# Transposing the softmax numerators of the keys: DMA transposes of f16 halves in place of TensorE transposes

## The chip, the cores and the metric

The kernel runs on one core of a Trainium2 chip. Its engines are TensorE (PE; PEld is its weight load), VectorE (DVE), ScalarE (ACT), GpSimd (POOL) and SyncE (SP), which issues every DMA of this kernel. The metric is the device time of one execution in microseconds (us), median of 3 runs.

## The reference, cut to what matters

`x` and `ctx_4096` are (16, 256, 2048) f32. Per batch element there is a linear cross-attention of 8 heads of 64 channels, then a LoRA mixture of 8 experts with top-2 gating.

```
qh = softmax(einsum('bcn,oc->bon', layernorm(x), Wq) over the 64 channels of a head) * 64**-0.5
kh = softmax(einsum('bcn,oc->bon', ctx, Wk) over n)            # n = 2048 columns
context = einsum('bhdn,bhen->bhde', kh, vh)                    # a sum over n
out = Wo @ einsum('bhde,bhdn->bhen', context, qh) + bo
x = x + out / norm(out) * g * sqrt(256)
x = x + sum over experts e of w_full[:, e] * (layernorm(x) @ lora_A[e].T @ lora_B[e].T)
```

The step at issue is the sum over n. TensorE sums over partitions, so the numerators exp(k - max), which are computed with their 512 channels on partitions (4 tiles of 128) and n along the free axis, must be turned so that n lies on partitions. Every f32 operand is held as a high and a low f16 half, and a product is three f16 matmuls (high x high, high x low, low x high).

## The kernel before, in words

One turn of `turns` (L233) handles batch element `a`, and beside it the second half of element `f`, the one before. There are 16 elements: a first turn with `a` alone, 15 with both (14 of them a hardware loop), and a last one with `f` alone. Each engine runs its own program in the order in which the code is written; semaphores join them.

A turn of PE (L974) has these parts:

- The K part. `k_tile(i)`, i = 0 to 15, makes channel tile j = i // 4, columns 512 * (i % 4), in a PSUM bank (6 matmuls). ACT copies it to `ke` (`k_copy`, L416), DVE takes its maximum (`max_k`, L579), and after four of them (nkm, L582) ACT takes the exponential of a row of 2048 in place (`exp_k`, L404; `kraw` is two slots of 2048 in `ke`). `ct_blocks` (L906) turns ctx itself, eight 128x128 blocks for every second i, and ACT copies them out (`ct_copy`, L421).
- The turning of the exponentials is `kt_blocks(kg)` (L933): 16 groups kg of four f32 128x128 transposes into PSUM. ACT writes the high half from there (`kt_high`, L411, 128x512) and DVE the low half (`kt_low`, L541, 128x512) into `kt`. The groups are dealt by hand: kg = 0 to 3 after `k_tile` 7 to 10 (KT_LAG), the rest by the table KT_AT. `kt` shares its memory `kq` with `qn`, the queries of the previous element.
- From i = 11 (MERGE_AT) on, eight steps u = 0 to 7 mix the remaining five `k_tile` with the mixture's first product of `f`: `z2_blocks` (L941, four f32 transposes), their halves on ACT (`z2_high`, L428) and DVE (`z2_low`), and two `project` (L963 to L970) per u. `z2_blocks(0)` needs both `z2_rows` (L632), which stand on DVE behind `max_k` 6 and 7; `z2_blocks(u+1)` waits for `z2_low(u)`.
- The product over n, 96 matmuls (the loop at L1026, `mac3` at L819 to L821, ps<-kq,ct_m), called here the KC product. It waits for all of `kt`.
- The Q part: queries, softmax, their transposes, the output tiles, and the second product of `f`.

SP's program for a turn loads the next ctx once `z1_split` is done (L289), stores the results of `f` (L296), loads `xres` (L307) and the next x (L263). No DMA is issued in the K part.

## Time and profile before

| | |
|---|---|
| median of 3 runs | 2614.78 us (2614.34 to 2619.84) |
| span of the profiled execution | 2613.2 us |
| PE busy | 2531.3 us, 97% of the span |
| DVE, ACT, POOL busy | 1792.7, 1526.1, 530.0 us |
| DMA share of 16 engines, queue of SP | 15.0% |

The span is the time from the first to the last instruction of the one profiled execution; the profile gives no device time of its own for that execution. The median lies 1.6 us above the span. Busy shares are averages over the whole span; PE's matmuls overlap, so that the time that one takes in the queue is read from the start of one to the start of the next.

### The profile page before, as it was taken

To read this page: it belongs to the slowest core of one execution; us is meant where nothing else is said; L and a number is where in the kernel's file an instruction comes from. 1 tells how busy PE (TensorE), PEld (TensorE's weight loads), DVE (VectorE), ACT (ScalarE), POOL (GpSimd) and SP (SyncE) were. 2 spreads that over 40 slices of the span, in tenths; PEclk is the share of its full clock that TensorE was granted. 3 is DMA by queue.
4 is the path that set the end of the run, shared out by engine and by line. 5 is a ranking of instruction groups with operands and counts; after the bars stand their busy time and mean duration, and the time that the engine had idled before them with its cause. 6 is when DMAs were issued, how large, how long until landed. Compare 5 with 4: busy or idle time off the path is not lost.

```text
span 2613.2 us, 42240 instructions
## 1 busy us (share of the span) xinstructions
PE 2531.3 (97%) x15296; PEld 1423.1 (54%) x15296; DVE 1792.7 (69%) x3445; ACT 1526.1 (58%) x3649; POOL 530.0 (20%) x432
## 2 busy tenths in 40 slices
PE   6899999999999999999999999999999999999988
PEld 3455555555555555555555555555555555555544
DVE  7866767677576766767667676775767667676662
ACT  7765647656465564655646575564665646656450
POOL 0221302223031220302213022130312203122130
PEclk8999999999999999999999999999999999999998
DMA  5101202012020120201112020120201202012010
GB/s 227 65 33 41 90 33 92 7 49 82 33 97 1 57 74 33 98 3 61 67 41 89 33 73 26 45 85 33 97 1 49 82 33 98 1 57 73 9 57 33
DMA packets 30071, 147.41 MB, mean 56 GB/s; under 512 B 3536, under 2 KB 3664, under 8 KB 21584
## 3 DMA queue, kind: packets, MB, share of 16 engines
q1 hardware_dynamic: 29904, 144.78, 15.0%
q8 instruction: 153, 2.51, 0.4%
q14 instruction: 14, 0.11, 0.0%
HBM read 111.22 MB, written 33.55 MB: 55 GB/s over the span
## 4 chain that ended last, share of the span: by engine, by line
issue 65%; POOL 16%; PE 14%; DVE 3%; ACT 1%; POOLq 0%; DMA 0%; DVEq 0%; ACTq 0%
POOL ke L341 9%; POOL xres L363 5%; PE ps L819 3%; PE ps L820 3%; PE ps L821 3%; POOL rno L357 1%; PE ps L969 1%; PE ps L963 1%; PE ps L964 1%; POOL rs L352 1%; PE tp L1092 1%; PE tp L933 0%; DVE kq L541 0%; PE tp L941 0%; DVE kmx L579 0%
## 5 line engine op out<-in xcount | busy, mean ns | idle before, releaser
L508 ACT ACTIVATE ke<-ps,nqm 128x64 f32<-128x64 f32 x2048 | 445.5, 338 | 79.0 <-DVE nqm L759 78.5
L341 POOL TENSOR_TENSOR ke<-ke,qrcp 128x512 f32<-128x512 f32 x256 | 286.1, 1118 | 842.7 <-DVE qrcp L770 842.7
L819 PE MATMUL ps<-kq,ct_m 128*128 128x512 f16 x1024 | 389.1, 380 | 9.5 <-DVE kq L541 7.6
L820 PE MATMUL ps<-kq,ct_m 128*128 128x512 f16 x1024 | 389.2, 380 | 0.0
L821 PE MATMUL ps<-kq,ct_m 128*128 128x512 f16 x1024 | 389.0, 380 | 0.0
L541 DVE SCALAR_TENSOR_TENSOR kq<-tp,kq 128x512 f16<-128x512 f32 x427 | 289.8, 679 | 140.9 <-ACT kq L411 103.4
L520 ACT ACTIVATE kq<-tp 128x512 f16<-128x512 f32 x256 | 156.2, 610 | 177.1 <-PE tp L1092 177.1
L416 ACT ACTIVATE ke<-ps 128x512 f32<-128x512 f32 x256 | 152.1, 602 | 178.1 <-PE ps L821 178.1
L579 DVE TENSOR_REDUCE kmx<-ke 128x1 f32<-128x512 f32 x256 | 174.3, 681 | 96.7 <-ACT ke L416 82.9
L755 DVE TENSOR_REDUCE nqm<-ps 128x8 f32<-128x512 f32 x256 | 176.3, 689 | 81.8 <-PE ps L821 76.7
L819 PE MATMUL ps<-opnd,wk 128*128 128x512 f16 x512 | 194.7, 380 | 19.4 <-ACT ke L441 10.6
L819 PE MATMUL ps<-wb,zt 128*128 128x512 f16 x512 | 194.3, 379 | 0.6 <-DVE zt L541 0.6
L819 PE MATMUL ps<-wq,opnd 128*128 128x512 f16 x512 | 194.6, 380 | 0.0
L820 PE MATMUL ps<-wq,opnd 128*128 128x512 f16 x512 | 194.6, 380 | 0.0
L821 PE MATMUL ps<-wq,opnd 128*128 128x512 f16 x512 | 194.6, 380 | 0.0
L820 PE MATMUL ps<-opnd,wk 128*128 128x512 f16 x512 | 194.6, 380 | 0.0
L821 PE MATMUL ps<-opnd,wk 128*128 128x512 f16 x512 | 194.5, 380 | 0.0
L963 PE MATMUL ps<-wa,zt 128*128 128x512 f16 x512 | 194.4, 380 | 0.0
L964 PE MATMUL ps<-wa,zt 128*128 128x512 f16 x512 | 194.4, 380 | 0.0
L820 PE MATMUL ps<-wb,zt 128*128 128x512 f16 x512 | 194.3, 379 | 0.0
L821 PE MATMUL ps<-wb,zt 128*128 128x512 f16 x512 | 194.2, 379 | 0.0
L969 PE MATMUL ps<-wa,zt 128*128 128x512 f16 x512 | 193.3, 377 | 0.0
(138 smaller groups left out, 4843.8 us busy)
## 6 DMA issues: line engine op xcount, KB each, us to landing
stage<-in_x SPq DMA_DIRECT2D x32, 1024.0 KB, 5.7
xres<-in_x SPq DMA_DIRECT2D x64, 512.0 KB, 6.7
out<-xres SPq DMA_DIRECT2D x64, 512.0 KB, 2.7
stage<-in_ctx SPq DMA_DIRECT2D x30, 1024.0 KB, 5.0
wb<-in_aT SPq DMA_DIRECT2D x1, 4096.0 KB, 17.7
yz<-in_bT SPq DMA_DIRECT2D x1, 2048.0 KB, 22.1
xres<-in_bT SPq DMA_DIRECT2D x1, 2048.0 KB, 26.2
stage<-in_ctx SPq DMA_DIRECT2D x3, 512.0 KB, 6.6
```

Source lines behind the costliest of these rows:

```text
L341: nc.gpsimd.tensor_tensor(e, e, r, ALU.mult).then_inc(q_nrm, 1)
L508: last = nc.scalar.activation(ke[:, (s - 1) % 8, cols], ps[:, Q_RING[(s - 1) % 3], cols], ACT.Exp, bias=nqm[:, (s - 1) % 4, h:h + 1], scal ...
L520: nc.scalar.activation(qn[:, HI, :, i * P:(i + 1) * P], tp[:, i % 2, :].rearrange("p (j n) -> p j n", j=HC), ACT.Copy, scale=S_Q).then_inc ...
L541: return nc.vector.scalar_tensor_tensor(out=out_, in0=raw, scalar=scale, in1=high, op0=ALU.mult, op1=ALU.subtract)
L579: nc.vector.reduce_max(kmx[:, i // 4, i % 4:i % 4 + 1], ke[:, i % 8, :], X).then_inc(kmx_done, 1)
L755: nc.vector.tensor_reduce(nqm[:, s % 4, :], ps[:, Q_RING[s % 3], :].rearrange("p (h d) -> p h d", h=HEADS), X, ALU.max, negate=True).then_ ...
L819: nc.tensor.matmul(acc, l_hi, r_hi, start=first, stop=False)
L820: nc.tensor.matmul(acc, l_hi, r_lo, start=False, stop=False)
L821: return nc.tensor.matmul(acc, l_lo, r_hi, start=False, stop=last)
L963: nc.tensor.matmul(ranks, z_hi, wa[:, HI, n, :], start=first, stop=False)
L964: nc.tensor.matmul(ranks, z_hi, wa[:, LO, n, :], start=False, stop=False)
L969: nc.tensor.matmul(ranks, z_lo, wa[:, HI, n, :], start=False, stop=final)
```

## The change

The exponentials are no longer turned by PE. After `exp_k(j)`, ACT writes the high half of the whole row, f32 128x2048 to f16, into a new buffer `kx` (one slot per half); DVE writes the low half (`k_low`). SP then issues a transposing DMA for each half (`turn_k`), which writes 16 blocks of 128x128 into `kt`: eight DMAs of 512 KB a turn. `kx` has one slot, so `kx` high of row j waits until the high DMA of row j-1 has landed (`kt_in`), and `k_low` the same for its half. `k_copy` 8 and 12 wait for `kx_lo`, since they write over the row that `k_low` reads. The KC product waits for all eight DMAs. `kt_blocks`, `kt_high`, `kt_low`, KT_LAG and KT_AT are gone. To make room, small tensors are placed in one tensor `few` or inside `zt`, and `pairmask` is f16; these move no instruction.

```diff
--- before.py
+++ after.py
@@ -47,9 +47,7 @@
 GATE_BANK = RING[1]
 KC_BANK = [4, 5]
 M_BANK = 5
-KT_LAG = 7
 MERGE_AT = 11
-KT_AT = [[4], [5], [6], [7, 8], [9, 10], [11, 12], [13, 14], [15]]
 Q_LAG = 4
@@ -123,35 +118,30 @@
...
         ke = sb("ke", [P, 8, 512], F32)
+        kx = sb("kx", [P, 2, N], F16)
...
+        few = sb("few", [P, 32], F32)
+        bo_c, g_c, ve1, ve2, rs1, rs2 = (few[:, 2 * i:2 * i + 2] for i in range(6))
+        nkm, ksum, krcp = (few[:, 12 + 4 * i:16 + 4 * i] for i in range(3))
+        mv1, mv2 = (few[:, 24 + 4 * i:28 + 4 * i].rearrange("p (c s) -> p c s", c=CC) for i in range(2))
+        gd, ge, gs = (scr[:, 144 + 2 * i:146 + 2 * i] for i in range(3))
...
@@ -281,7 +262,19 @@
             for i in range(2):
                 sp.dma_start(raw_b[i], bT[:, i * 4096:(i + 1) * 4096]).then_inc(b_in[i], 16)
+            def turn_k(a, f, j):
+                if f and j == 0:
+                    sp.wait_ge(out_ready, f.at(8, 8))
+                for h, split in ((HI, kx_hi), (LO, kx_lo)):
+                    sp.wait_ge(split, a.at(4, j + 1))
+                    sp.sem_inc(kt_go, 1)
+                    sp.dma_start_transpose(kt[:, h, :, j * P:(j + 1) * P], kx[:, h, :]).then_inc(kt_in[h], 16)
             def body(a, f, more):
+                for j in range(HC if a else 0):
+                    turn_k(a, f, j)
                 if more:
                     for c in range(CC):
@@ -403,16 +396,17 @@
                 act.wait_ge(k_max, a.at(4, j + 1))
                 nc.scalar.activation(kraw[:, j % 2, :], kraw[:, j % 2, :], ACT.Exp, bias=nkm[:, j:j + 1],
                                      accum_out=ksum[:, j:j + 1]).then_inc(k_exp, 1)
-            def kt_high(a, f, kg):
-                act.wait_ge(kt_ready, a.at(16, kg + 1))
-                j, t = kg // 4, kg % 4
-                src = kt_bank(f, kg).rearrange("p (n d) -> p n d", n=4)
-                nc.scalar.activation(kt[:, HI, 4 * t:4 * t + 4, j * P:(j + 1) * P], src, ACT.Copy,
-                                     scale=S_K).then_inc(kt_hi, 1)
+                act.wait_ge(k_exp, a.at(4, j + 1))
+                if j:
+                    act.wait_ge(kt_in[HI], a.at(64, 16 * j))
+                nc.scalar.activation(kx[:, HI, :], kraw[:, j % 2, :], ACT.Copy, scale=S_K).then_inc(kx_hi, 1)
             def k_copy(a, i):
                 act.wait_ge(k_ready, a.at(16, i + 1))
+                if i in (8, 12):
+                    act.wait_ge(kx_lo, a.at(4, i // 4 - 1))
                 nc.scalar.activation(ke[:, i % 8, :], k_bank(i), ACT.Copy, scale=1.0 / (S_C * S_W)).then_inc(k_copied, 1)
             def ct_copy(a, m):
@@ -451,8 +445,6 @@
                         exp_k(a, i // 4 - 1)
                     if f and i == MERGE_AT - 1:
                         z2_high(f, 0)
-                    if i >= KT_LAG:
-                        kt_high(a, f, i - KT_LAG)
                     if i == MERGE_AT - 1:
                         exp_k(a, 1)
@@ -470,8 +462,6 @@
                         exp_k(a, 3)
                     if f and u + 1 < GROUPS:
                         z2_high(f, u + 1)
-                    for kg in KT_AT[u] if a else []:
-                        kt_high(a, f, kg)
                     if not f:
                         split_weight(u + 1)
@@ -502,6 +492,9 @@
                 for s in range(1, NT + Q_LAG if a else 0):
                     if s <= NT:
+                        if s == 1:
+                            act.wait_ge(kx_lo, a.at(4, 4))
                         act.wait_ge(q_neg, a.at(16, s))
                         for h in range(HEADS):
                             cols = slice(h * DH, (h + 1) * DH)
@@ -582,12 +575,12 @@
                     nc.vector.tensor_reduce(nkm[:, i // 4:i // 4 + 1], kmx[:, i // 4, :], X, ALU.max,
                                             negate=True).then_inc(k_max, 1)
-            def kt_low(a, f, kg):
-                dve.wait_ge(kt_hi, a.at(16, kg + 1))
-                j, t = kg // 4, kg % 4
-                src = kt_bank(f, kg).rearrange("p (n d) -> p n d", n=4)
-                where = (slice(4 * t, 4 * t + 4), slice(j * P, (j + 1) * P))
-                low(kt[:, LO, where[0], where[1]], src, S_K, kt[:, HI, where[0], where[1]]).then_inc(kt_done, 1)
+            def k_low(a, j):
+                dve.wait_ge(kx_hi, a.at(4, j + 1))
+                if j:
+                    dve.wait_ge(kt_in[LO], a.at(64, 16 * j))
+                low(kx[:, LO, :], kraw[:, j % 2, :], S_K, kx[:, HI, :]).then_inc(kx_lo, 1)
             def sum_squares(t, nb):
                 dve.wait_ge(out_used, t.at(8, 2 * nb + 2))
@@ -686,8 +679,8 @@
                         max_k(a, i)
                         if f and i == MERGE_AT - 1:
                             z2_low(f, 0)
-                        if i >= KT_LAG:
-                            kt_low(a, f, i - KT_LAG)
+                        if i == 6:
+                            k_low(a, 0)
                     for what, nb in tail.get(i, []):
                         what(f, nb)
                     if f and i == 5:
@@ -703,8 +696,8 @@
                         max_k(a, i)
                     if f and u + 1 < GROUPS:
                         z2_low(f, u + 1)
-                    for kg in KT_AT[u] if a else []:
-                        kt_low(a, f, kg)
+                    if a and u in (0, 2, 5):
+                        k_low(a, (1, 0, 2, 0, 0, 3)[u])
                     if not f:
                         split_weight(u + 1)
                     if a:
@@ -896,8 +889,6 @@
                 if m:
                     pe.wait_ge(ct_done, a.at(8, m))
-                if f and 2 * m > MERGE_AT:
-                    pe.wait_ge(kt_done, a.at(16, KT_AT[2 * m - MERGE_AT][-1] + 1))
                 dst = tp[:, 0, :].bitcast(F16).rearrange("p (h n c) -> p h n c", h=2, n=2)
                 for h in range(2):
                     for q in range(2):
@@ -907,33 +898,6 @@
                                                        opnd[:, h, c, n * P:(n + 1) * P], ident16[:, :])
                 last.then_inc(ct_ready, 1)
-            def kt_blocks(a, f, kg):
-                j, t = kg // 4, kg % 4
-                if t == 0:
-                    pe.wait_ge(k_exp, a.at(4, j + 1))
-                if not f:
-                    if kg > 2:
-                        pe.wait_ge(kt_done, a.at(16, kg - 2))
-                elif kg in (1, 2):
-                    pe.wait_ge(t_done, f.at(8, 4 + 2 * kg))
-                elif kg in (3, 12):
-                    pe.wait_ge(k_copied, a.at(16, 10 if kg == 3 else 15))
-                elif kg > 12:
-                    pe.wait_ge(kt_done, a.at(16, kg - 1))
-                elif kg > 3:
-                    m = min((kg + KT_LAG + 1) // 2, NT // 2) if kg < 8 else (7 if kg == 8 else 8)
-                    pe.wait_ge(ct_done, a.at(8, m))
-                    if kg > 4:
-                        pe.wait_ge(kt_done, a.at(16, kg))
-                for q in range(4):
-                    n = 4 * t + q
-                    last = nc.tensor.transpose(kt_bank(f, kg)[:, q * P:(q + 1) * P],
-                                               kraw[:, j % 2, n * P:(n + 1) * P], ident[:, :])
-                last.then_inc(kt_ready, 1)
             def z2_blocks(f, gr):
                 for q in range(2):
                     for t in range(CC):
@@ -947,7 +911,7 @@
                 if gr + q == 0:
                     if a:
-                        pe.wait_ge(kt_done, a.at(16, 4))
+                        pe.wait_ge(k_copied, a.at(16, 10))
                     else:
                         pe.wait_ge(out_used, f.at(8, 6))
                 n = 2 * gr + q
@@ -985,11 +949,8 @@
                         ct_blocks(a, f, i // 2)
                     if f and i == MERGE_AT - 1:
-                        pe.wait_ge(kt_done, a.at(16, 1))
                         pe.wait_ge(z2_ready, f.at(2, 2))
                         z2_blocks(f, 0)
-                    if i >= KT_LAG:
-                        kt_blocks(a, f, i - KT_LAG)
                 if f and not a:
                     spread_norms(f, 2)
                     squared_norms(f, None, 3)
@@ -1011,18 +972,15 @@
                         if u + 1 < GROUPS:
                             z2_blocks(f, u + 1)
                         project(a, f, u, 0)
-                    if a:
-                        kt_blocks(a, f, KT_AT[u][0])
                     if f:
                         project(a, f, u, 1)
-                    for kg in KT_AT[u][1:] if a else []:
-                        kt_blocks(a, f, kg)
                 if a:
                     pe.wait_ge(k_copied, a.at(16, 16))
                     pe.wait_ge(ct_done, a.at(8, 8))
-                    pe.wait_ge(kt_done, a.at(16, 16))
+                    for h in (HI, LO):
+                        pe.wait_ge(kt_in[h], a.at(64, 64))
                     for n in range(NT):
                         for c in range(CC):
                             last = mac3(ps[:, KC_BANK[c], :], ct[:, HI, n, c * P:(c + 1) * P],
```

DVE, loop turn, around the two `z2_rows` (yz<-xres), before:

```order
L579 TENSOR_REDUCE kmx<-ke 128x1 [waits k_copied]
L632 TENSOR_SCALAR yz<-xres,mv,rs 128x2048
L578 REGISTER_ALU
L579 TENSOR_REDUCE kmx<-ke 128x1 [waits k_copied]
L582 TENSOR_REDUCE nkm<-kmx 128x1 [waits kmx_done]
L541 SCALAR_TENSOR_TENSOR kq<-tp,kq 128x4x128 [waits kt_hi]
L632 TENSOR_SCALAR yz<-xres,mv,rs 128x2048
```

and after:

```order
L572 TENSOR_REDUCE kmx<-ke 128x1 [waits k_copied]
L579 REGISTER_ALU
L534 SCALAR_TENSOR_TENSOR kx<-ke,kx 128x2048 [waits kx_hi]
L625 TENSOR_SCALAR yz<-xres,few 128x2048
L571 REGISTER_ALU
L572 TENSOR_REDUCE kmx<-ke 128x1 [waits k_copied]
L575 TENSOR_REDUCE few<-kmx 128x1 [waits kmx_done]
L625 TENSOR_SCALAR yz<-xres,few 128x2048
```

A 128x2048 low half (L534) now stands ahead of both `z2_rows`, where one of 128x512 stood between them.

ACT, loop turn, from the first exponential on, before:

```order
L404 ACTIVATE ke,ksum<-ke,nkm 128x2048 [waits k_max]
L415 REGISTER_ALU
L416 ACTIVATE ke<-ps 128x512 [waits k_ready]
L415 REGISTER_ALU
L416 ACTIVATE ke<-ps 128x512 [waits k_ready]
L419 REGISTER_ALU
L421 ACTIVATE ct_m<-tp 128x2x512 [waits ct_ready]
L411 ACTIVATE kq<-tp 128x4x128 [waits kt_ready]
```

and after:

```order
L397 ACTIVATE ke,few<-ke,few 128x2048 [waits k_max]
L403 ACTIVATE kx<-ke 128x2048 [waits k_exp]
L406 REGISTER_ALU
L410 ACTIVATE ke<-ps 128x512 [waits k_ready]
L406 REGISTER_ALU
L410 ACTIVATE ke<-ps 128x512 [waits k_ready]
L413 REGISTER_ALU
L415 ACTIVATE ct_m<-tp 128x2x512 [waits ct_ready]
L406 REGISTER_ALU
L410 ACTIVATE ke<-ps 128x512 [waits kx_lo,k_ready]
```

The high half of 128x2048 (L403) comes between the exponential and the copies 6 and 7 with `ct_copy(3)` behind them, and copy 8 has a new wait.

SP, loop turn, which had none of this ahead of its first load:

```order
L271 ISA [waits out_ready]
L273 DMA_TRANSPOSE kq<-kx 128x16x128 [waits kx_hi]
L273 DMA_TRANSPOSE kq<-kx 128x16x128 [waits kx_lo]
L271 REGISTER_ALU
L273 DMA_TRANSPOSE kq<-kx 128x16x128 [waits kx_hi]
...
L282 ISA [waits z1_split]
L282 DMA stage<-in_ctx 128x2048
```

The eight transposing DMAs alternate between high and low and stand ahead of the load of the next ctx.

## Rows read from the trace of the kernel before

**Rows 1.** The page: busy time of PE, and granted TensorE clock in 40 slices.

```profile
PE 2531.3 (97%) x15296; PEld 1423.1 (54%) x15296; DVE 1792.7 (69%) x3445; ACT 1526.1 (58%) x3649; POOL 530.0 (20%) x432
PEclk8999999999999999999999999999999999999998
```

**Rows 2.** One K part by engine: stretch, busy (count), PEclk, DMA share, GB/s.

```profile
1104.70:1166.30 61.60, 60.40 (x432) 36.58 (x433) 41.41 (x72) 37.51 (x56) 9.00 (x6) 1.00 0.00 1
```

**Rows 3.** Waits of PE in a whole loop turn: us, times, longest.

```profile
PE ps L819 <- ACT ke L441: 1.1, 1, 1.1
PE tp L941 <- DVE zt L541: 0.5, 1, 0.5
PE tp L906 <- DVE kq L541: 0.2, 1, 0.2
```

**Rows 4.** Timeline of PE, same K part: start, us, engine, line, operation.

```profile
1104.76 0.39 PE L819 MATMUL ps<-opnd,wk 128*128 128x512 f16 x1 [1.10 <-ACT ke L441]
...
1122.37 0.61 PE L906 MATMUL tp<-ident,opnd 128*128 128x128 f16 x8
1122.82 0.60 PE L933 MATMUL ps<-ident,ke 128*128 128x128 f32 x4
1123.26 0.38 PE L819 MATMUL ps<-opnd,wk 128*128 128x512 f16 x1
...
1124.56 0.60 PE L941 MATMUL tp<-ident,yz 128*128 128x128 f32 x4
...
1128.40 0.39 PE L963 MATMUL ps<-wa,zt 128*128 128x512 f16 x1
...
1129.82 0.63 PE L933 MATMUL tp<-ident,ke 128*128 128x128 f32 x4
1130.29 0.38 PE L963 MATMUL ps<-wa,zt 128*128 128x512 f16 x1
...
1166.31 0.38 PE L819 MATMUL ps<-kq,ct_m 128*128 128x512 f16 x1
```

**Rows 5.** Timeline of ACT, same turn.

```profile
1116.71 2.00 ACT L404 ACTIVATE ke<-ke,nkm 128x2048 f32<-128x2048 f32 x1
...
1118.69 1.08 ACT L416 ACTIVATE ke<-ps 128x512 f32<-128x512 f32 x2
1119.64 1.04 ACT L421 ACTIVATE ct_m<-tp 128x1024 f16<-128x1024 f16 x1
1120.55 0.62 ACT L411 ACTIVATE kq<-tp 128x512 f16<-128x512 f32 x1
...
1169.58 3.71 ACT L483 ACTIVATE opnd<-stage 128x2048 f16<-128x2048 f32 x2 [4.14 <-DVE stage L724]
```

**Rows 6.** Timeline of DVE, same turn.

```profile
1120.20 1.33 DVE L632 TENSOR_SCALAR yz<-xres,mv,rs 128x2048 f32<-128x2048 f32 x1
1121.45 0.68 DVE L579 TENSOR_REDUCE kmx<-ke 128x1 f32<-128x512 f32 x1
...
1122.84 1.34 DVE L632 TENSOR_SCALAR yz<-xres,mv,rs 128x2048 f32<-128x2048 f32 x1
...
1171.52 4.50 DVE L541 SCALAR_TENSOR_TENSOR opnd<-stage,opnd 128x2048 f16<-128x2048 f32 x2 [0.72 <-ACT opnd L483]
```

**Rows 7.** DMA issues: count, KB each, median us from issue to landing.

```profile
out<-xres SPq DMA_DIRECT2D x64, 512.0 KB, 2.7
wb<-in_aT SPq DMA_DIRECT2D x1, 4096.0 KB, 17.7
```

**Rows 8.** Landing of `xres` loads of 512 KB, L307: minimum, median, maximum.

```profile
DMA to landing us min/median/max: 3.9/6.7/9.4
```

**Rows 9.** Timeline of PE in the first turn.

```profile
96.17 0.28 PE L819 MATMUL ps<-wo,ct_m 128*128 128x256 f16 x1 [2.17 <-DVE ct_m L781]
```

**Rows 10.** Stretch of the first turn: PE busy (count), PEclk, DMA share, GB/s.

```profile
97.30:100.70 3.40, 3.40 (x13) 0.50 0.00 0
```

## What the change should do to the time, before it was run

> **What bounds the kernel now.** The page comes first: PE is busy for 97% of the span, and its clock is at full in all slices but the first and the last [rows 1]. The waits of PE in a loop turn are next: 1.8 us in all, with an exponential's turning in none of the long ones [rows 3]. So PE's queue sets the end, and what leaves that queue is won unless PE then waits. The change touches the K part only, from k_tile(0) at 1104.76 to the KC product at 1166.31, 61.55 us [rows 4]. There DVE is busy for 41 us of it, ACT for 38, and the DMA engines do nothing [rows 2]. Both engines thus have room on average, but each step of PE waits for a particular copy, so averages do not settle it; the order does.
>
> **What goes from PE.** 16 groups of four transposes a turn. One takes 0.44 us of the queue in the first part (1122.82 to 1123.26) and 0.47 among the projections (1129.82 to 1130.29) [rows 4]: 4 x 0.44 + 12 x 0.47 = 7.4 us, and some 0.9 us of small gaps ahead of them go too. If PE waited for nothing new, a K part would take 61.55 - 8.3 = 53.3 us.
>
> **What comes to ACT and DVE.** Each loses 16 pieces of 128x512 and gets 4 of 128x2048. ACT: 16 x 0.48 = 7.7 us (two in a row take 0.95, [rows 5]) against 4 x 1.86 = 7.4 (half of 3.71, [rows 5]). DVE: 16 x 0.6 against 4 x 2.25 (half of 4.50, [rows 6]), 9.6 against 9.0. The sums are equal, but the work is now in lumps, and what stands behind a lump is late. I walk through one turn with these durations: a copy 0.48, ct_copy 0.91, exponential 1.98, DVE maximum or low half of 128x512 0.6, z2_rows 1.25 each, k_tile 1.3 (1123.26 to 1124.56), ct_blocks 0.45, z2_blocks 0.44, project 1.42 (1128.40 to 1129.82) [rows 4 to 6]. Times are those of the trace less 1100.
> - The first exponential still runs from 16.7 to 18.7 on ACT. The high half follows to 20.8, so copies 6 and 7 and ct_copy(3) end at 22.7, which is 2.0 later than the 1120.55 at which ACT went on before. ct_blocks(4) waits for ct_copy(3): PE, now free for it at 21.2, waits **1.5 us**.
> - DVE takes maximum 6 at 21.35, the low half from 21.95 to 24.2, z2_rows(0) to 25.4, maximum 7, z2_rows(1) to 27.5. Before, the second z2_rows started at 1122.84 and took 1.34, so it was done at 24.2, just ahead of z2_blocks(0) at 24.56. Now PE is there at 24.5 and waits until 27.6: **3.1 us**. This is the dearest place.
> - ACT at row 1: z2_high(0) at 28.2, exponential 28.7 to 30.7, high half to 32.8, copy 11, ct_copy(5), z2_high(1) to 34.7; DVE's low half of it by 35.4. z2_blocks(2) of PE waits **0.9**, z2_blocks(1) 0.2 before it.
> - Row 2: the exponential starts at 41.7, the high half ends at 45.8, z2_high(3) and z2_low(3) at 47.0; PE is at z2_blocks(4) at 45.1 and waits **1.9**.
> - Row 3: exponential from 53.7, high half to 57.8, z2_low(6) to 59.0, low half from 58.95 to 61.2. PE waits 0.4 and 0.1 and has done its last project at **65.3**.
> The new waits add up to 8.2 us and eat the 8.3 that went, up to the rounding of the walk: PE reaches the KC product at 65.3, against 66.3 before, **1.0 us earlier** a turn, before any word of the DMAs.
>
> **The DMAs.** The last low half is issued at about 61.3 and must land before the KC product, whose first matmuls read it; nothing covers it but the 4.0 us of PE's last two projections. With a landing time L, PE starts at the later of 65.3 and 61.3 + L. L = 4 keeps the 1.0 us, L = 5 gives it back. No row shows a transposing DMA. The nearest are DMAs of the same 512 KB: 2.7 us to landing from SBUF (out<-xres) [rows 7], and 3.9 to 9.4 us, median 6.7, into SBUF for four in a row [rows 8]. A piece of the destination is 128 f16, 256 bytes, where these move rows of 4 KB, so the far upper end is the 4096 KB load that took 17.7 us [rows 7]. I take L = 6.0, the middle of 2.7 and 9.4: PE starts at 67.3, **+1.0 us** a turn against before.
>
> The Trainium skill, DMA: Bandwidth & Descriptors, sections Latency and other measured facts and Anatomy of one DMA, gives 261 GB/s for a DMA transpose with such a destination and a fixed 2 us; an estimate from that is 512 KB / 261 GB/s + 2 = 4.0 us, by which the sum would be 1.0 us a turn faster, the first rival below. The skill's VectorE: DVE Perf Modes, section The three transpose paths, has 1309 ns for one 128x128 block by DMA; an estimate of 16 blocks one after the other is 21 us for each DMA, which belongs to the serial rival below. No run here shows either.
>
> A DMA also holds back its successor on the one queue, and kx has one slot. High halves are issued at 20.8, 32.8, 45.8, 57.8 and each must land before the next is written (30.9, 43.9, 55.9): any L up to 9.4 fits. The low halves (24.2, 37.6, 49.2) must land by 35.4, 46.9 and 58.9: up to 9.3 fits. SP has nothing else to do there; the ctx load behind the DMAs is due only after z1_split.
>
> **The clock.** In the first turn a wait of 2.17 us on PE, with more slack ahead of it [rows 9], is followed by 3.4 us at a granted clock of 0.50, that is 1.2 GHz [rows 10], a loss of 1.7 us. Waits of 1.1 us in the loop turns left it at full [rows 1, 3]. The wait of 3.1 us may do the same, but the slower matmuls then fall on the waits behind it (0.2, 0.9, 1.9), so I book nothing. The wait of 2.0 us ahead of the KC product (65.3 to 67.3) stands before work that waits for nothing: **+1.7 us**.
>
> **The sum.** +1.0 + 1.7 = +2.7 us a turn, 15 turns with both elements: +40.5. The first turn has no projections, there ACT and DVE also split weights; their sums are equal, I book 0. The last turn has no K part. 2613.2 + 40.5 = 2653.7 for the span, and the median of before lies 1.6 above it: **2655 us**, 1.5% slower.
>
> **The rivals.**
> - Faster, quick DMAs: L up to 4. The mechanism is that the projections of u = 6 and 7 hide the last transfer, and it decides from L below 5 us (no clock loss then). For it: 2.7 us for the same bytes out of SBUF [rows 7]. Against it: loads into SBUF took 3.9 at best [rows 8], and pieces of 256 bytes. 15 x -1.0: 2600 us.
> - Faster, all is won: the lumps delay nobody (z2_rows and ct_copy have more room than my walk gives them), and L is short. 15 x -8.3: 2490. Against it: z2_rows was only 0.4 us ahead of PE before [rows 4, 6].
> - Serial DMAs: each occupies the queue for s, and the next gets no bandwidth until then. Eight of them from 20.9 on end at 20.9 + 8s; this passes the chain above from s = 5.8. s = 6.7, the median of rows 8, gives 74.5, +8.2 and the clock's 1.7: +149, 2764. s = 9.4: 96.1, 15 x 31.5 = +472, near 3090. At 17.7 it would be 162.5, some 4080.
> - Between: L from 4.7 to 5.3, everything within 5 us of 2615.
> - The forecast's own range, L from 5.3 to 9.4 with overlapping DMAs: from +0.3 to +4.4 + 1.7 a turn, 2620 to 2706.
>
> **How the numbers follow.** The forecast has 0.43, quick DMAs 0.22, all won 0.05, between 0.10, serial 0.20. A measurement of this kernel can tell about 0.2%, 5 us. Faster: 0.27, within: 0.10, slower: 0.63. The range leaves out the case of 2490 and the upper half of the serial one (above s of about 7, 2800): 2598 to 2800. Without the other cases it would be 2620 to 2706.
>
> **What the profile will show.** L933 is gone, PE's busy time falls by some 110 us or less, and the idle time goes to new rows: PE waiting in tp<-ident,yz for DVE yz (z2_rows) about 3 us a turn, in tp<-ident,opnd for ACT's ct_copy about 1.5, and ahead of the KC product for a DMA, about 2. The landing time of kq<-kx stands among the DMA issues: 6 us in my forecast, up to 4 for the quick case; the serial case shows landing times that grow along a turn and ACT or DVE waiting for kt_in. The PEclk row falls below 9 in each turn's K part if the clock's term is right. I am wrong if z2_blocks(0) does not wait, or if L is far outside 2.7 to 9.4.

## The result, and the profile of the changed kernel

The changed kernel takes 2655.97 us in the median of four runs (2649.59 to 2657.07), the kernel before 2614.72 (2614.34 to 2619.84). The ratio is 1.0146, with a 95% interval of 1.0132 to 1.016: slower by 1.5%. The prediction said 2655 us. The number was right; the experiments show that of its parts only some were.

The page of the changed kernel, against [rows 1]: share of each engine, granted clock in 40 slices, the queues, and the new DMA (count, median us from issue to landing).

```profile
span 2654.6 us, 40125 instructions
...
PE 2449.9 (92%) x14272; PEld 1316.1 (50%) x14272; DVE 1770.5 (67%) x3253; ACT 1506.9 (57%) x3457; POOL 529.9 (20%) x432
...
PEclk8899999999999999999999999999999999999998
...
q1 hardware_dynamic: 296144, 211.91, 29.1%
...
q14 instruction: 79, 0.65, 0.1%
...
kq<-kx SPq DMA_TRANSPOSE x128, 4.3
```

PE has 1024 instructions and 81 us of work less, and the span is 41.4 us longer: PE is now idle for 8% of it. A transposing DMA lands after 4.3 us, not after the 6.0 that I took. The one odd line is q14, a queue that the page calls "instruction": 79 packets. The kernel before has 14 of them, nine before 280 us and five after 2420 us, none in the loop turns between.

The waits of PE in one K part of the loop, 1128.3 to 1191.4 (us in total, times, longest), against [rows 3]:

```profile
PE tp L905 <- DVE yz L625: 2.9, 1, 2.9
PE tp L905 <- DVE zt L534: 2.2, 2, 1.8
PE tp L897 <- ACT ct_m L415: 1.3, 1, 1.3
PE ps L812 <- ACT ke L435: 1.1, 1, 1.1
PE ps L812 <- issue: 0.8, 1, 0.8
PE ps L837 <- POOL rno L350: 0.4, 1, 0.4
PE ps L812 <- DMA kq<-kx: 0.3, 1, 0.3
```

Three of these are the forecast waits: z2_blocks(0) for z2_rows 2.9 (forecast 3.1), ct_blocks(4) for ct_copy 1.3 (1.5), z2_blocks(4) 1.8 (1.9). A fourth, z2_blocks(2) for z2_low (forecast 0.9), shows only in a turn in which the clock stays at full, further on. The wait for the DMA ahead of the KC product is 0.3, where 2.0 was forecast. The 0.8 "issue" was forecast nowhere.

To see where the 41.4 us lie I cut both traces at the first exponential of each turn (`exp_k` of row 0 on ACT). That gives the start, the first turn, 14 turns, and the rest:

| from | to | before | changed | difference |
|---|---|---|---|---|
| start | first exponential, turn 0 | 20.6 | 21.4 | +0.8 |
| turn 0 | turn 1 | 140.3 | 154.2 | +13.9 |
| turn 1 | turn 15, mean of 14 | 159.14 | 160.76 | +1.62 each, +22.7 |
| turn 15 | end | 224.4 | 228.4 | +4.0 |

So a turn costs 1.6 us more and not 2.7, and a third of the loss lies in the first turn, where I had booked nothing. Inside a turn the timeline moves the place as well: from k_tile(0) to the first exponential 13.57 us (1128.36 to 1141.93), before 11.95 [rows 4, 5], +1.6; from there to the KC product 49.40 (to 1191.33), before 49.60, -0.2. In the two turns of the changed kernel without a stretch of slow clock it is 48.97, -0.6. The part that the change touches is no slower at all; the top of the turn is, which it hardly touches.

Timeline of DVE at that top, first the kernel before, then the changed one (start, us, line, what it waited for):

```profile
1103.70 0.16 DVE L599 TENSOR_SCALAR ssq<-ps 128x4 f32<-128x4 f32 x1 [1.97 <-PE ps L836]
1104.22 0.69 DVE L594 TENSOR_TENSOR ke<-ke 128x512 f32<-128x512 f32 x1 [0.36 <-ACT ke L441]
```

```profile
1127.32 0.16 DVE L592 TENSOR_SCALAR ssq<-ps 128x4 f32<-128x4 f32 x1 [1.97 <-PE ps L829]
1130.30 1.14 DVE L587 TENSOR_TENSOR ke<-ke 128x512 f32<-128x512 f32 x1 [2.82 <-issue]
```

The first of each pair is the last instruction of the loop's body on VectorE, the second is the first of the next turn. Before, it starts 0.36 us after it could; now 2.82, for nothing that the profile names.

Then the first turn: the landings of the transposes over the whole run, and PE's wait ahead of the first KC product with ACT's ahead of the high half of row 1.

```profile
DMA to landing us min/median/max: 4.2/4.3/18.6
```

```profile
44.21 1.91 ACT L403 ACTIVATE kx<-ke 128x2048 f16<-128x2048 f32 x1 [10.82 <-DMA kq<-kx]
...
47.57 1.03 PE L897 MATMUL tp<-ident,opnd 128*128 128x128 f16 x8 [13.38 <-ACT ct_m L415]
...
73.94 0.59 PE L812 MATMUL ps<-kq,ct_m 128*128 128x512 f16 x1 [20.50 <-DMA kq<-kx]
```

The first transpose is issued at 25.5 us, behind the 8 MB of aT and bT, which SP had queued from 13.6 to 15.4 us.

Last, the clock. It falls in the loop, but at another place than forecast: in 14 stretches of 3.4 or 6.8 us between turn 1 and turn 15, 12 of them behind the wait of 2.9 us. (The PEclk row of the page shows nothing of it: one slice is 66 us, in which a stretch of 3.4 us at 0.50 leaves 0.97.) The stretches around one (span, then busy us and count of PE, PEld, DVE, ACT, POOL, clock, DMA share, GB/s):

```profile
1152.70:1153.60 0.90, 0.87 (x6) 0.68 (x7) 0.90 (x2) 0.18 (x1) 0.00 (x0) 1.00 0.57 106
1153.60:1157.00 3.40, 3.40 (x17) 2.20 (x16) 1.45 (x3) 3.29 (x4) 0.00 (x0) 0.50 0.02 5
1157.00:1160.40 3.40, 3.40 (x25) 1.70 (x24) 1.30 (x3) 2.91 (x4) 0.00 (x0) 1.00 0.35 66
```

In a turn without such a stretch, PE waits once more behind it, at z2_blocks(2):

```profile
1964.65 0.66 PE L905 MATMUL tp<-ident,yz 128*128 128x128 f32 x4 [0.84 <-DVE zt L534]
```

With the stretch this wait is gone: the slower matmuls take up its time. From the first exponential to the KC product it is 48.97 us without a stretch and 49.38 to 49.45 with one of 3.4 us, so the stretch costs some 0.4 us there and not the 1.7 that a clock of 0.50 takes from busy matmuls. A double one of 6.8 us costs 1.7 (50.66 and 50.71).

Three things thus had to be explained: the waits behind the lumps, the first turn, and the top of the loop.

### The profile page after: what moved, and what is told of

It is laid out like the page before. It is cut to its first block, busy times and chain, and to the rows that moved or that the text cites. A ratio compares the mean times of both kernels' runs of the same rounds, so it can differ in the third digit from the quotient of the medians.

```text
span 2654.6 us, 40125 instructions
## 1 busy us (share of the span) xinstructions
PE 2449.9 (92%) x14272; PEld 1316.1 (50%) x14272; DVE 1770.5 (67%) x3253; ACT 1506.9 (57%) x3457; POOL 529.9 (20%) x432
## 4 chain that ended last, share of the span: by engine, by line
issue 65%; POOL 15%; PE 13%; DVE 3%; ACT 2%; DMA 1%; POOLq 0%; ACTq 0%; DVEq 0%; SPq 0%
POOL ke L334 9%; POOL xres L356 5%; PE ps L812 3%; PE ps L813 3%; PE ps L814 3%; DMA kq<-kx 1%; POOL rno L350 1%; POOL few L345 1%; PE tp L1050 1%; ACT ke L397 1%; DVE kx L534 1%; PE ps L927 1%; PE ps L933 1%; PE ps L928 0%; PE tp L905 0%
## 5 line engine op out<-in xcount | busy, mean ns | idle before, releaser
L812 PE MATMUL ps<-opnd,wk 128*128 128x512 f16 x512 | 201.7, 394 | 28.1 <-ACT ke L435 13.5
L534 DVE SCALAR_TENSOR_TENSOR zt<-tp,zt 128x512 f16<-128x512 f32 x160 | 108.5, 686 | 156.2 <-ACT zt L422 154.4
L813 PE MATMUL ps<-opnd,wk 128*128 128x512 f16 x512 | 202.1, 395 | 0.0
L814 PE MATMUL ps<-opnd,wk 128*128 128x512 f16 x512 | 201.6, 394 | 0.0
L534 DVE SCALAR_TENSOR_TENSOR kq<-tp,kq 128x512 f16<-128x512 f32 x256 | 171.9, 672 | 39.8 <-ACT kq L513 39.8
L927 PE MATMUL ps<-wa,zt 128*128 128x512 f16 x512 | 194.7, 380 | 0.0
L928 PE MATMUL ps<-wa,zt 128*128 128x512 f16 x512 | 194.5, 380 | 0.0
```

The costliest lines, as they stand in the source:

```text
L534: return nc.vector.scalar_tensor_tensor(out=out_, in0=raw, scalar=scale, in1=high, op0=ALU.mult, op1=ALU.subtract)
L812: nc.tensor.matmul(acc, l_hi, r_hi, start=first, stop=False)
L813: nc.tensor.matmul(acc, l_hi, r_lo, start=False, stop=False)
L814: return nc.tensor.matmul(acc, l_lo, r_hi, start=False, stop=last)
L927: nc.tensor.matmul(ranks, z_hi, wa[:, HI, n, :], start=first, stop=False)
L928: nc.tensor.matmul(ranks, z_hi, wa[:, LO, n, :], start=False, stop=False)
```

## Experiments

Every kernel ran beside the kernel before on the same chip, and its ratio is against the median of the kernel before in that session (2614.7 to 2617.5). "Turn" is the mean of the 14 turns of the table above. All runs:

| kernel | time us | against before (95%) | first turn | turn | turn 15 to end |
|---|---|---|---|---|---|
| before | 2614.7 | | 140.3 | 159.14 | 224.4 |
| changed | 2656.0 | 1.0146 (1.0132, 1.016) | 154.2 | 160.76 | 228.4 |
| e_rows | 2622.3 | 1.0028 (1.0017, 1.004) | 153.9 | 158.69 | 222.9 |
| e_split | 2607.8 | 0.9956 (0.9941, 0.997) | 153.9 | 157.83 | 221.4 |
| e_bt | 2641.9 | 1.0107 (1.009, 1.0124) | 146.2 | 160.30 | 228.2 |
| e_phase | 2630.3 | 1.0058 (1.0041, 1.0074) | 153.5 | 159.31 | 224.6 |
| e_dve9 | 2640.8 | 1.0087 (1.0068, 1.0106) | 153.8 | 159.59 | 227.9 |
| b_dve247 | 2661.6 | 1.0166 (1.0149, 1.0182) | 141.4 | 160.95 | 225.4 |
| e_plain | 2650.8 | 1.0138 (1.0121, 1.0155) | 154.3 | 160.54 | 225.4 |
| e_late | 2648.5 | 1.0136 (1.0117, 1.0154) | 156.3 | 160.21 | 226.1 |
| e_behind | 2692.9 | 1.0286 (1.0269, 1.0303) | 155.1 | 163.78 | 226.5 |
| b_small | 2617.1 | 1.0000 (0.9991, 1.001) | 137.8 | 159.21 | 225.1 |
| e_rbp | 2594.2 | 0.9905 (0.9889, 0.9922) | 142.1 | 157.30 | 224.1 |
| e_best | 2550.0 | 0.9748 (0.9735, 0.9762) | 144.3 | 154.41 | 220.5 |

### The top of the loop: where the code lies

The loop's body on VectorE has 275 instructions (284 before), with 186 ahead of it (195 before), since the first turn lost instructions too. e_phase puts idle ones ahead of the loop (waits already fulfilled, two of which make one instruction) so that the body starts where it did:

```diff
+PAD_DVE, PAD_PE, PAD_ACT = 18, 132, 12
...
-                    act.wait_ge(first_in[nb], 16)
+                    for _ in range(1 + (0 if nb else PAD_ACT)):
+                        act.wait_ge(first_in[nb], 16)
...
-            dve.wait_ge(consts3, 3)
+            for _ in range(1 + PAD_DVE):
+                dve.wait_ge(consts3, 3)
...
-            pe.wait_ge(consts2, 1)
+            for _ in range(1 + PAD_PE):
+                pe.wait_ge(consts2, 1)
```

> The changed kernel with idle instructions ahead of the loop alone (9 on VectorE, 66 on TensorE, 6 on ScalarE: waits already fulfilled), so that on these three engines the loop's first instruction stands as many instructions from the program's start as in the kernel before (195, 659, 242). The loop's own instructions are untouched. Theory A (the top of each loop turn is 1.6 us slower because of where the code of the loop lies: VectorE starts its first instruction 2.82 us after it was released, and instruction packets on queue q14 stand beside it, which the kernel before has only at its start): the stall goes, K part's start to first exponential takes 12 us again, a turn 159.2 to 159.5, time about 2632 to 2636 us. Rival B (the stall has to do with what the loop does: SP's transposes, the wait for a late buffer): turns stay at 160.9, 2655 to 2658.

Measured: 2630.3 us, 25.7 less, turns of 159.31. The same place on DVE, and the queue on the page:

```profile
1118.33 0.16 DVE L595 TENSOR_SCALAR ssq<-ps 128x4 f32<-128x4 f32 x1 [1.97 <-PE ps L833]
1118.85 0.69 DVE L590 TENSOR_TENSOR ke<-ke 128x512 f32<-128x512 f32 x1 [0.36 <-ACT ke L437]
```

```profile
q14 instruction: 14, 0.11, 0.0%
```

The 2.82 are 0.36 again, and the packets on q14 in the loop are gone. From k_tile(0) to the first exponential a turn takes 11.95 again, as before. Not one instruction of the loop differs from the changed kernel. The last part is back at 224.6 as well.

e_dve9 has the 9 instructions on VectorE alone, with the same code otherwise:

> The changed kernel with the 9 idle instructions ahead of the loop on VectorE alone. If VectorE's jump back is the whole of it, the 2.8 us ahead of its first loop instruction go, a turn falls from 160.9 to about 159.3 and the time to about 2631, as with all three engines shifted (2630.3). If TensorE's own 0.8 us in k_tile(1) counts too, it stands between: 2634 to 2648. If VectorE's part was covered anyway: 2650 or more.

Measured: 2640.8 us, between, as the second case has it. DVE's stall and the packets of q14 are gone with the 9 (14 packets), so q14 goes with VectorE. PE still stalls in k_tile(1), and a turn takes 0.3 us more than in e_phase (159.59), the last part 3.3 more. PE's waits from 200 to 2400 us (total, times, longest), and another instruction queue, q8, on the pages of the changed kernel and of e_phase:

```profile
PE ps L815 <- issue: 8.0, 12, 2.3
```

```profile
q8 instruction: 148, 2.42, 0.4%
...
q8 instruction: 138, 2.26, 0.3%
```

In 9 of its loop turns the changed kernel has a packet on q8 some 4.3 us after k_tile(0), just over 1 us behind the end of PE's stall; e_phase has it in none. So the queue runs otherwise there in the kernels with the stall; that it is the cause is not shown. Which of the idle instructions removes it, the 66 on TensorE or the 6 on ScalarE, no run takes apart in this kernel; e_best, further on, has none on ScalarE and no such wait either.

b_dve247 does the reverse: the kernel before, its loop untouched, with 247 idle instructions ahead of it on VectorE (195 + 247 = 442 = 186 + 256):

```diff
+PAD_DVE, PAD_PE, PAD_ACT = 247, 0, 0
...
-            dve.wait_ge(consts3, 3)
+            for _ in range(1 + 2 * PAD_DVE):
+                dve.wait_ge(consts3, 3)
```

> The kernel before, with 247 idle instructions ahead of the loop on VectorE (a wait already fulfilled), so that its loop starts at instruction 442, 256 behind the 186 of the changed kernel. Nothing in the loop is changed. If a loop's start modulo 256 instructions decides whether the jump back is slow, then the kernel before gets the same stall: VectorE about 2.8 us late at the top, turns 160.2 to 160.9 in place of 159.2, 2634 to 2650 us with up to 10 us for the idle instructions at the start. If it depends on the start and the length together (284 instructions here, 275 there), or on something of the change, turns stay at 159.2 and only the start is up to 10 us later: 2615 to 2627.

Measured: turns of 160.95 in place of 159.14. The idle instructions themselves took 22 us at the start (first exponential at 42.6 in place of 20.6), more than the 10 that I had allowed, so the total is above the range given and the turn is what counts. The stall of the changed kernel, in a kernel without the change:

```profile
1135.92 0.16 DVE L602 TENSOR_SCALAR ssq<-ps 128x4 f32<-128x4 f32 x1 [1.97 <-PE ps L840]
1138.92 1.13 DVE L597 TENSOR_TENSOR ke<-ke 128x512 f32<-128x512 f32 x1 [2.84 <-issue]
```

```profile
q14 instruction: 81, 0.66, 0.1%
```

So the stall belongs to the place of the loop's code on VectorE, not to what the change does there. Starts at 186 and 442 have it; 195 (bodies of 284 and 275) and 190 (body of 279, in e_split below) have not. The Trainium skill, Runtime: NRT & Kernel Launch, section Instruction fetch mechanics, has that code is fetched in blocks of 256 instructions, that an engine other than TensorE holds two of them, and that a taken branch to a target outside these two waits for a DMA fetch. The runs fit this if a block's edge lies between the instructions 186 and 190 of my count: a body from 186 to 461 then touches three blocks, one from 190 or 195 two. That the fetches of q14 stand beside the stall is shown; that the block's edge is just there is inferred from these five pairs of start and length.

### The waits behind the lumps

e_rows moves each z2_rows one step up, z2_rows(0) into the 2.4 us in which DVE had nothing to do ahead of the 6th maximum:

```diff
-                    if f and i in (6, 7):
-                        z2_rows(f, i - 6)
+                    if f and i in (5, 6):
+                        z2_rows(f, i - 5)
```

> The changed kernel, but VectorE computes z2_rows(0) behind mean_rstd at i = 5 and z2_rows(1) behind the low half at i = 6, one step earlier each. Theory A (lumps: z2_blocks(0) waits 2.90 us because the low half of 128x2048 stands ahead of both z2_rows on VectorE; in the trace VectorE idles 2.4 us just ahead of the 6th maximum, where a z2_rows of 1.34 us fits): the wait falls to about 0.8 us, the stretch of granted clock 0.50 behind it goes in most turns, and a turn (160.9 us from first exponential to first exponential) becomes 2.1 to 2.8 us shorter; 15 turns, about 2615 to 2625 us. Rival B (the waits further on, 1.84 ahead of z2_blocks(4), hang on ScalarE's exponentials and take back what is won): a turn is shorter by under 0.7 us, 2646 or more.

Measured: 2622.3 us, in A's range; turns of 158.69, 2.07 less, just under A's 2.1. z2_blocks(0) waits 0.86:

```profile
1136.70 0.66 PE L905 MATMUL tp<-ident,yz 128*128 128x128 f32 x4 [0.86 <-DVE yz L625]
```

The clock then falls in two of the 14 turns, and in neither behind this wait. So the order of two instructions against one lump was worth 34 us of the time, the clock's 0.5 us a turn with it.

e_split leaves the work and halves the lumps. It also puts those of row 0 ahead of the 6th maximum, so it does not tell their size from their place:

```diff
+                for p, done in enumerate((half_hi, kx_hi)):
+                    cols = slice(p * 1024, p * 1024 + 1024)
+                    nc.scalar.activation(kx[:, HI, cols], kraw[:, j % 2, cols], ACT.Copy, scale=S_K).then_inc(done, 1)
...
+                    if i == 6:
+                        for p in range(2):
+                            if a:
+                                k_low(a, 0, (p,))
+                            if f:
+                                z2_rows(f, p)
```

> The changed kernel with each half written in two pieces of 128x1024 on ScalarE and VectorE. Of row 0, VectorE runs piece, z2_rows(0), piece, z2_rows(1), all ahead of the 6th maximum; the copies 8 and 9 wait for the first piece of the low half alone. Same work, smaller lumps; the DMAs are the same. Theory A (the size and place of the lumps decide the waits): the wait of 2.90 us ahead of z2_blocks(0) falls below 0.5, a turn becomes 2.5 to 3.3 us shorter than 160.9; the top of the loop may be moved too, since the loop has other instruction counts: 2602 to 2622 us. Rival B (ScalarE's sum of exponential, high half and copies is the chain): a gain of under 1.5 us a turn, 2634 or more.

Measured: 2607.8 us, 0.4% faster than the kernel before, turns of 157.83. PE's waits from 200 to 2400 us, some 14 turns:

```profile
PE tp L912 <- DVE zt L537: 52.8, 42, 1.9
PE tp L904 <- ACT ct_m L418: 20.0, 14, 1.4
PE ps L819 <- issue: 13.3, 13, 2.5
...
PE tp L912 <- DVE yz L630: 2.4, 14, 0.2
```

The wait for z2_rows fell from 2.9 to 0.2 us. Part of the gain moved on: z2_blocks(1) now waits 1.4, since z2_low(0) stands behind three maxima, and the wait for ct_copy is unchanged, as the copies 6 and 7 still stand behind the exponential and the high half. In this kernel DVE has no stall at the top (q14 has 14 packets), but PE's own is there, with the 13.3 us of "issue". From k_tile(0) to the first exponential a turn takes 12.75 us in the mean of 13 turns, in the changed kernel 13.43; from there to the KC product 47.06 in place of 49.54. So of the 2.9 us a turn some 0.7 are the code's place and 2.5 the lumps, the clock with them.

### The first turn

e_bt issues the loads of bT later:

```diff
-            for i in range(2):
-                sp.dma_start(raw_b[i], bT[:, i * 4096:(i + 1) * 4096]).then_inc(b_in[i], 16)
...
                     turn_k(a, f, j)
+                    if not f and j < 2:
+                        sp.dma_start(raw_b[j], bT[:, j * 4096:(j + 1) * 4096]).then_inc(b_in[j], 16)
```

> The changed kernel, but the two loads of bT (2 MB each) are issued in the first turn behind the transposes of key rows 0 and 1, not ahead of all of them. Theory A (first turn: the first transposes stand behind 8 MB of loads in the same DMA queue and land up to 18.6 us after issue, and the first turn takes 14 us more than before, 154.2 against 140.3): the first turn takes 142 to 146 us, the longest landing of kq<-kx falls below 12, time about 2644 to 2648 us, loop turns unchanged. Rival B (the first turn is long because lumps and weight splits share ScalarE and VectorE there): the first turn stays at 150 or more, 2652 to 2656.

Measured: 2641.9 us; the first turn takes 146.2, 8.0 less, and the longest landing is 9.6 us in place of 18.6.

```profile
DMA to landing us min/median/max: 4.2/4.3/9.6
```

```profile
37.85 1.03 PE L897 MATMUL tp<-ident,opnd 128*128 128x128 f16 x8 [4.41 <-ACT ct_m L415]
...
64.93 0.59 PE L812 MATMUL ps<-kq,ct_m 128*128 128x512 f16 x1 [21.11 <-DMA kq<-kx]
```

PE's wait of 13.38 is 4.41, and the KC product starts 9.0 us earlier; aT's 4 MB are still ahead of the first transposes. So the queue ahead of the transposes makes most of the first turn's loss. The first KC product still starts 4.2 us later than before (at 60.70 there); what of that is aT and what the lumps, no run shows. PE waits 20 us ahead of it, where before it had the transposes to do. Another 6 us come from the loop (160.30), though nothing there was edited: the waits are those of the changed kernel, 2.90 among them, but the clock fell behind it in 2 of the 14 turns only. That is the price of the 12 stretches that are missing: 14 x 0.46 / 12 = 0.54 us each, in the mean of single and double ones. Since the edit touches nothing in the loop, this part of the gain isn't the edit's.

### The DMAs themselves

e_plain copies the same bytes without transposing them:

```diff
-                    sp.dma_start_transpose(kt[:, h, :, j * P:(j + 1) * P], kx[:, h, :]).then_inc(kt_in[h], 16)
+                    sp.dma_start(kt[:, h, :, j * P:(j + 1) * P],
+                                 kx[:, h, :].rearrange("p (n d) -> p n d", n=NT)).then_inc(kt_in[h], 16)
```

> The changed kernel with each transposing DMA replaced by a plain DMA of the same 512 KB from kx to the same columns of kt, in pieces of 256 bytes: the key blocks are not transposed, so the output is another one. Theory A (in the loop turns the transposes cost nothing, since they land in 4.3 us behind PE's projections, and PE waits for them 0.3 us): turns stay within 0.4 us of 160.9, only the first turn may differ; 2645 to 2660 us. Rival B (transposing costs something beyond the wait that names it: SP's 1.9 us per issue, code fetched for it, or its small writes in SBUF getting in the way of VectorE and ScalarE): a turn loses the 1.6 us by which the top of the loop got slower, 2630 or less.

Measured: 2650.8 us, turns of 160.54: transposing costs at most 0.2 us a turn over a plain copy of the same pieces, which lands in 4.1 us against 4.3.

```profile
q14 instruction: 79, 0.65, 0.1%
...
kq<-kx SPq DMA_DIRECT2D x128, 512.0 KB, 4.1
```

e_late was to make the last transpose of a turn land 2 us later:

```diff
+LATE = 22
...
                     sp.wait_ge(split, a.at(4, j + 1))
+                    for _ in range(2 * LATE if j == HC - 1 and h == LO else 0):
+                        sp.wait_ge(first_in[0], 16)
```

> The changed kernel with 22 idle instructions on SP ahead of the last low half's transpose of each turn (in the 247 of the run with the shifted kernel before, one took 22 us / 247 = 0.09 us): the last transpose is issued and lands 2.0 us later, as if its landing took 6.3 us, which is what the prediction had assumed (6.0). Theory A (the prediction's term: 65.3 against 61.3 + L, and a wait ahead of the KC product is followed by a stretch of clock 0.50 that costs 1.7 us): PE's wait for kq<-kx grows from 0.3 to about 2.3 us, and a turn from 160.9 to 164.6; 2711 us. Rival B (the wait counts, the clock does not, since only 0.5 us a stretch was seen so far): a turn of 162.9 to 163.4, 2686 to 2693. Rival C (the wait is taken back behind the KC product): under 2675.

Measured: 2648.5 us. The run doesn't tell the theories apart, since it didn't do what it was to do: the KC product came 4.53 us after the low half's end, before it 4.48. The trace has the reason: in turn 2 DVE writes that low half from 42.21 to 44.49 us after the first exponential, and SP runs its 22 idle instructions from 43.26 to 44.56, ahead of the low half's end, 0.06 us each, so the transpose is issued 0.12 us after that end in place of 0.09. It shows one thing beside: its clock fell in none of the 14 turns, which take 160.21, 0.55 less than those of the changed kernel.

e_behind does it with a small DMA in front:

```diff
                     sp.wait_ge(split, a.at(4, j + 1))
+                    if j == HC - 1 and h == LO:
+                        sp.dma_start(spare[:, :], bo).then_inc(spare_in, 16)
+                        sp.wait_ge(spare_in, a.at(16, 16))
```

> The changed kernel, but SP issues the last low half's transpose of each turn only when a DMA of 1 KB, issued once that low half is written, has landed (into a tile that nothing reads). The idle instructions on SP had moved nothing (PE waited 5.1 us for kq<-kx in 14 turns against 3.9). D is the delay that this adds, to be read from PE's wait for kq<-kx, which grows from 0.3 to 0.3 + D; from the 2.7 us that 512 KB took out of SBUF, D is estimated at 1.5 to 2.5 us. Theory A (the prediction's terms for a late landing: it adds D and, behind a wait of about 2 us, a stretch of clock 0.50 that costs 1.7): a turn grows from 160.5 by D + 1.7, 3.2 to 4.2 us, 2696 to 2718. Rival B (the wait counts in full, the clock falls in some turns alone, 0.5 us each): D to D + 0.5, 2671 to 2695. Rival C (what follows the KC product has room, so the wait is taken back): under 0.7 us a turn, below 2666.

Measured: 2692.9 us, turns of 163.78. The small DMA lands after 1.7 us (a row of the page, ahead of the waits of PE from 200 to 2400 us), and PE's wait for the transposes is 28.6 us in 14 turns, 2.04 each in place of 0.28, so D is 1.76.

```profile
spare<-in_bo SPq DMA_DIRECT2D x16, 1.0 KB, 1.7
```

```profile
PE ps L817 <- DMA kq<-kx: 28.6, 14, 2.3
```

The turn grew by 3.02, D + 1.26: between A (D + 1.7) and B (up to D + 0.5), while the time is still in B's range. The turns of this one run show why. Both of these KC products start behind the same wait:

```profile
389.88 0.38 PE L817 MATMUL ps<-kq,ct_m 128*128 128x512 f16 x1 [2.02 <-DMA kq<-kx]
...
552.95 0.38 PE L817 MATMUL ps<-kq,ct_m 128*128 128x512 f16 x1 [2.06 <-DMA kq<-kx]
```

The stretches from their first to their last matmul (span, PE busy, clock, DMA share, GB/s):

```profile
389.88:410.40 20.52, 20.52 (x96) 1.00 0.27 103
552.95:575.20 22.25, 22.25 (x96) 0.92 0.25 95
```

From the start of the first matmul to that of the last, the product takes 20.50 us in five of the 14 turns and 22.18 to 22.19 in the nine in which the clock falls in it. So a stretch behind the KC wait costs 1.69 us, all that a clock of 0.50 takes in 3.4 us, since no wait stands behind it; it comes in 9 of 14 turns, and 9 x 1.69 / 14 is 1.09 of the 1.26. Behind the z2 wait a stretch of 3.4 us costs 0.4 to 0.7 here (51.1 to 51.4 us from the first exponential to the KC product in place of 50.7), much as in the changed kernel.

### One part alone, and all together

b_small is the kernel before with the change's new layout of the small tensors alone (`few`, the gate's tiles in `zt`, pairmask in f16):

> The kernel before with one part of the change alone: the small tensors put together in few, and those of the gate and the gate's weights laid into zt, pairmask in f16. Instructions and their order are those of before. If this part costs nothing, as the prediction had it: 2612 to 2619 us, turns 159.2. If columns of one tile written by VectorE, ScalarE and POOL, or pairmask in f16, cost something: 2622 or more.

Measured: 2617.1 us, ratio 1.0000 (0.9991 to 1.001), turns of 159.21. That part costs nothing, as booked.

e_rbp has the edits of e_rows, e_bt and e_phase together:

> The three edits together: z2_rows one step earlier, the bT loads behind the first transposes, and the idle instructions ahead of the loop. If the three causes are separate, their gains add up: 2655.6 - 33.3 - 13.7 - 25.3 = 2583 us, faster than both kernels, turns of 157.2. If they share something (the clock, which falls in fewer turns once a wait is short), some 5 us less: up to 2592. Above 2600 they are not separate.

Measured: 2594.2 us, faster than both kernels, but 11 us more than the sum and just above the 2592 of shared causes. The turn is 157.30 where the three gains give 160.76 - 2.07 - 0.46 - 1.45 = 156.78. e_rows and e_bt both had lost the stretches of slow clock, and one can't lose them twice; that is e_bt's 14 x 0.46, some 6 of the 11. Most of the rest lies behind turn 15, where e_rows had gained 5.5 and e_phase 3.8, together only 4.2; why is open.

e_best adds to the edits of e_split, e_bt and the idle instructions two that e_split's waits asked for:

```diff
-                        if f and i == MERGE_AT - 1:
+                        if f and i == MERGE_AT - 2:
                             z2_low(f, 0)
...
+                        if f and i == 13:
+                            z2_high(f, u + 1)
                         if i % 4 == 1:
                             exp_k(a, i // 4 - 1)
```

with the first ahead of the maximum of its step and not behind it.

> All together, faster than both kernels if the causes are right: halves in two pieces with z2_rows between them, z2_low(0) ahead of the 9th maximum, z2_high(3) ahead of the exponential of row 2, the bT loads behind the first transposes, the idle instructions that put VectorE's and TensorE's loop at 195 and 659. Waits left in a turn: about 1.4 for ct_copy, 0.5 and 0.3 further on, of the 7 to 8 us of the changed kernel. Turns of 153.5 to 155.5 us, 2540 to 2570 us. If the chain through ScalarE (exponential, halves, copies) decides instead, the waits only move: turns of 156.5 to 157.5, 2580 to 2594.

Measured: 2550.0 us, 2.5% faster than the kernel before (0.9748, 0.9735 to 0.9762) and 4.0% faster than the changed one. Its waits of PE from 200 to 2360 us:

```profile
PE tp L918 <- DVE zt L541: 21.7, 42, 0.9
PE tp L910 <- ACT ct_m L420: 20.0, 14, 1.4
PE ps L824 <- ACT ke L440: 10.5, 13, 1.1
PE ps L824 <- DMA kq<-kx: 6.3, 14, 0.8
PE tp L918 <- DVE yz L635: 2.3, 14, 0.2
```

The turn is 154.41, 4.7 less than before the change. PE's busy time in a turn is 7.2 less than before (150.19 against 157.38 us in the mean of 13 turns) and its waits are 2.5 more.

## Why the prediction was right, and where it was wrong

**PE sets the end, and 8.3 us leave its queue.** Right in the main. 81 us of busy time are gone in the whole run (the forecast said up to 110), and once the new waits are cut, the time follows (e_best). In e_best, whose clock never falls in the loop, 7.2 us a turn are gone, close to the 7.4 of the transposes; of the 0.9 us of gaps nothing shows.

**The lumps delay what stands behind them.** Right, and the best part of the prediction: 1.5, 3.1, 0.9, 1.9 and 0.4 us were forecast, and a turn at full clock has 1.3, 2.9, 0.84, 1.8 and 0.4. e_rows shows that the longest hangs on the place of z2_rows against the lump, and e_split that place and size together decide. One sentence of the sum is wrong: waits of 8.2 that eat the 8.3 would leave PE at 66.2, not at 65.3. The 65.3 came from the walk itself, and it holds: without its last wait PE would be at the KC product 48.7 us after the first exponential, 65.4 on the prediction's scale. With the measured landing the walk gives 65.6, 0.7 ahead of before; the trace has 0.6 ahead in turns at full clock and 0.2 with a slow stretch behind z2.

**The landing time L = 6.0.** Mis-sized: 4.3 measured. What went wrong is the choice of the middle between 2.7 and 9.4. The estimate from the Trainium skill, DMA: Bandwidth & Descriptors, sections Latency and other measured facts and Anatomy of one DMA, 4.0, was nearer, though the section on the anatomy fits its 2 us to DMAs issued from GpSimd. PE's wait was 0.3 and not 2.0, and the +1.0 of this step was not there. e_behind puts the landing where the forecast had it (6.1 us after the low half's end), and shows that the step's arithmetic holds: PE starts 50.7 us after the first exponential, 67.4 against the forecast 67.3, and all of it is kept.

**The clock.** +1.7 us behind the KC wait did not occur, because that wait did not. The price itself was right: where e_behind makes the wait, a stretch costs 1.69. It comes in 9 of 14 turns, where the forecast had it in all. Behind the z2 wait nothing was booked, on the ground that the slower matmuls fall on the waits behind it. They do, on the 0.84 of z2_blocks(2) among them, but not with all of their 1.7: 0.4 us per single stretch and 1.7 per double one were left, some 0.5 a turn.

**First turn booked at 0.** Wrong: +14.7 with the start. The step failed because it compared only the sums of ACT and DVE there and not what SP's queue holds when the transposes are issued; the landing of 22 to 26 us of the bT loads stood in the profile's page. e_bt gets 8 of it back; the other 6 are not taken apart.

**The loop's top.** No step of the prediction spoke of it: +1.6 us a turn and some 4 behind the last turn, 25.7 us in all by e_phase. It isn't a result of what the change does but of how many instructions stand ahead of the loop.

**The sum.** 15 x 2.7 = 40.5 was forecast, 41.4 measured as 22.7 + 14.7 + 4.0. The agreement is luck: two terms were too high, the landing by 1.7 us a turn (+1.0 against -0.7) and the clock by 1.2 (1.7 against 0.5), 15 x 2.9 = 43 us together; two were left out, the first turn (14.7) and the code's place (25.7 by e_phase), 40 us. Take the code's 25.7, the first turn's 14.7 and the clock's 14 x 0.55 (the turn of the changed kernel against that of e_late, whose clock never falls) off, and the changed kernel would be at some 2608, 7 us under the kernel before: the mechanism of the case "quick DMAs", half as large as its 15 us. That is a sum and not a run, and e_rbp shows that such gains don't add up fully. The serial rival is out (by its place in a turn, a transpose lands in 4.3 us in the median, the sixth of eight in 4.8, and the eighth in 4.3 again), and so is "all is won".

## What to carry to other kernels

When pieces of work are joined into a lump on an engine, list what stands behind the lump and who waits for it: the sums can be equal and the critical engine still loses what it won, and the order or a cut in two gives it back. For a new DMA, read what its queue holds at every place where it is issued, in the first turn too. And when a loop gets slower at a place that the change doesn't touch, with "issue" as the cause, shift the code by a few idle instructions before explaining it: here 9 on VectorE, 66 on TensorE and 6 on ScalarE were worth 1% of the time.

## What the runs showed of the hardware

- Behind the jump back of the loop, VectorE's first instruction starts 0.36 or 2.8 us after it could, by the place of the body in the program, for a body of 275 to 284 instructions. The slow case has about 5 packets a turn on q14, the fast one none. TensorE has a smaller stall in k_tile(1) (up to 2.5 us in e_split), without q14 but with more packets on q8 (148 against 138).
- A transposing DMA of 128x2048 f16 within SBUF lands in 4.3 us, a plain one with the same 256-byte pieces in 4.1. It occupies SP's issue for 1.93 us in the median, the plain one for 0.59. Behind 8 MB of loads in the same queue it lands in up to 18.6.
- The same wait of 2.9 us is followed by 3.4 or 6.8 us at a granted clock of 0.50 in 12 of 14 turns of one run and in 2 of 14 turns of another. The same 3.4 us cost 1.69 us where PE has no wait behind them (e_behind) and 0.4 where it has.
- 247 idle instructions took 22 us on VectorE, 0.09 each; 22 on SP took 1.3 us, 0.06 each.
